# Softmax maxima taken as the second key half plus the rectified difference of the key halves, for the 48 slots ahead of the loop

## The diff under test

For the slots ahead of the loop, a maximum over both key halves is found as max(s1, s2) = s2 + max(s1 - s2, 0). Half of the differences of the two key halves is stacked as a third set of keys (kind "d", four stacks). For two of every four slots, TensorE now multiplies the queries by this difference and ScalarE writes the rectified result, times 2, to SBUF. For the other two slots VectorE adds that to the second half's scores in PSUM and reduces, in one instruction. Slots of the loop keep their reduction. The order of projections, stacks and value tiles around the slots changes, VectorE empties every other stack, and the first slot waits for ten stacks instead of twelve.

```diff
-PROJECT_ORDER = ((0, 2), (0, 0), (0, 1), (1, 2), (1, 0), (1, 1))
+PROJECT_ORDER = ((0, 2), (0, 0), (1, 2), (0, 1), (1, 0), (1, 1))
+PROJECT_BANKS = (0, 1, 1, 0, 1, 0)
+DIFFERENCE = len(PROJECT_ORDER)
...
-STACKS = ([("k", n, 0, u) for n in range(NCH) for u in range(UNITS)] +
-          [("q", n, m, j) for n in range(NCH) for m in range(KD) for j in range(TPC)])
-KEY_STACKS = NCH * UNITS
-EARLY_STACKS = KEY_STACKS + TPC
+STACKS = ([("k", 0, 0, u) for u in range(UNITS)] + [("q", 0, 0, j) for j in range(TPC)] +
+          [("d", 0, 0, 0), ("k", 1, 0, 0), ("k", 1, 0, 1), ("d", 0, 0, 1), ("k", 1, 0, 2), ("k", 1, 0, 3), ("d", 0, 0, 2), ("d", 0, 0, 3)] +
+          [("q", 0, 1, j) for j in range(TPC)] + [("q", 1, m, j) for m in range(KD) for j in range(TPC)])
+KEYS_STACKED = 14
+QUERIES_STACKED = (20, 28)
+EARLY_STACKS = 8
+AHEAD_STACKS = 10
+STACK_SLOT = {5: 10, 7: 11, 9: 12, 11: 13, 13: 14, 15: 15, 17: 16, 19: 17, 21: 18, 23: 19,
+              31: 20, 33: 21, 35: 22, 37: 23, 39: 24, 41: 25, 43: 26, 45: 27}
+PROJECT_SLOT = {25: 4, 28: 5}
+VALUE_SLOT = {30: 0, 32: 1, 34: 2, 36: 3, 38: 4, 40: 5, 42: 6, 44: 7}
+
+
+def compared(a):
+
+
+    return a < AHEAD
+
+
+def by_difference(a):
+    return compared(a) and a % 4 // 2 == 0
+
+
+DIFFERENCES = [sum(by_difference(b) for b in range(a + 1)) for a in range(NSLOTS)]
+REDUCED = [a + 1 - DIFFERENCES[a] for a in range(NSLOTS)]
...
-    by_dve = [t < EARLY_STACKS and t % 2 == 1 for t in range(len(STACKS))]
+    by_dve = [t % 2 == 1 for t in range(len(STACKS))]
...
+        KDIF = k.sb(ctx, "k_difference_stack", [P, UNITS, CH], F16)
+        DIF = k.sb(ctx, "k_difference", [P, CH], F32)
+        RL = k.sb(ctx, "positive_difference", [P, 3, CH], F32)
...
                 def project(i):
                     n, m = PROJECT_ORDER[i]
                     if i >= 2:
-                        pe.wait_ge(low_ready, i - 1)
+                        pe.wait_ge(low_ready, (2, 1, 3, 4)[i - 2])
+                    if i >= 3:
+                        pe.wait_ge(subtracted, 1)
                     for d in range(KD):
-                        mm = pe.matmul(PS[:, i % 2, :], WT[:, d, m * P:(m + 1) * P], XT[:, d, cols_at(n * CH, CH)],
+                        mm = pe.matmul(PS[:, PROJECT_BANKS[i], :], WT[:, d, m * P:(m + 1) * P], XT[:, d, cols_at(n * CH, CH)],
                                        start=(d == 0), stop=(d == 1))
                     mm.then_inc(projected, 1)
...
                 def stack(t):
                     kind, n, m, j = STACKS[t]
-                    i = PROJECT_ORDER.index((n, KD if kind == "k" else m))
-                    pe.wait_ge(low_ready, i + 1)
+                    if kind == "d":
+                        i = DIFFERENCE
+                        pe.wait_ge(difference_low, 1)
+                    else:
+                        i = PROJECT_ORDER.index((n, KD if kind == "k" else m))
+                        pe.wait_ge(low_ready, i + 1)
                     if before[t] is not None:
                         pe.wait_ge(stacked_dve if by_dve[before[t]] else stacked_act, nth[before[t]])
                     for part in range(SPLIT):
-                        mm = pe.matmul(PS[:, stack_bank[t], :], PK[:, kind == "k", part, j, :], PP[:, i, part, :],
+                        mm = pe.matmul(PS[:, stack_bank[t], :], PK[:, kind != "q", part, j, :], PP[:, i, part, :],
                                        start=(part == 0), stop=(part == SPLIT - 1))
                     mm.then_inc(stack_psum, 1)
 
...
-                    if held is not None:
-                        pe.wait_ge(consumed[held[0]], held[1] + 1)
+                    if held is not None and held[0] == "turned_out":
+                        pe.wait_ge(norm_done, held[1] + 1)
+                    elif held is not None and by_difference(held[1]):
+                        pe.wait_ge(rectified, DIFFERENCES[held[1]])
+                    elif held is not None:
+                        pe.wait_ge(max_done, REDUCED[held[1]])
                     return PS[:, bank, :]
...
                 def maxima(a):
                     p, j, half, e = a // MSLOTS, a % MSLOTS // 4, a % 4 // 2, a % 2
-                    if a % MSLOTS == 0:
-                        stacks_done(pe, max(KEY_STACKS + p, EARLY_STACKS - 1))
-                    rows = slice(HALF * e, HALF * e + QROWS)
-                    pe.matmul(take("max", a), QS[rows, p, j * P:(j + 1) * P],
-                              KS[rows, (p // 2) % NKV, half * CH:(half + 1) * CH], start=True, stop=True).then_inc(a_ready, 1)
+                    if a == 0:
+                        stacks_done(pe, AHEAD_STACKS - 1)
+                    if a == 2 * MSLOTS:
+                        stacks_done(pe, AHEAD_STACKS + 1)
+                    if a == AHEAD:
+                        stacks_done(pe, len(STACKS) - 1)
+                    rows, unit = slice(HALF * e, HALF * e + QROWS), (p // 2) % NKV
+                    keys = KDIF[rows, unit, :] if by_difference(a) else KS[rows, unit, half * CH:(half + 1) * CH]
+                    pe.matmul(take("max", a), QS[rows, p, j * P:(j + 1) * P], keys, start=True, stop=True).then_inc(a_ready, 1)
...
                 project(1)
                 for d in range(KD):
                     norm.turn(pe, NCH - 1, d)
-                project(2)
-                norm.wait(pe, NCH - 1)
-                project(3)
                 for t in range(EARLY_STACKS):
                     stack(t)
-                late = {2: [lambda: project(4)], 5: [lambda: project(5)]}
-                for i in range(TPC):
-                    late[8 + i] = [lambda i=i: stack(EARLY_STACKS + i)]
-                    late[22 + i] = [lambda i=i: stack(EARLY_STACKS + TPC + i)]
-                    late[27 + i] = [lambda i=i: stack(EARLY_STACKS + 2 * TPC + i)]
-                for t in range(TT):
-                    late[12 + t] = [lambda t=t: values(t)]
+                norm.wait(pe, NCH - 1)
+                project(2)
+                project(3)
+                for t in range(EARLY_STACKS, AHEAD_STACKS):
+                    stack(t)
                 for a in range(AHEAD):
                     maxima(a)
-                    for job in late.get(a, ()):
-                        job()
+                    if a in PROJECT_SLOT:
+                        project(PROJECT_SLOT[a])
+                    if a in STACK_SLOT:
+                        stack(STACK_SLOT[a])
+                    if a in VALUE_SLOT:
+                        values(VALUE_SLOT[a])
...
+                def rectify(a):
+                    i = DIFFERENCES[a] - 1
+                    act.wait_ge(a_ready, a + 1)
+                    if i >= 3:
+                        earlier = DIFFERENCES.index(i - 2)
+                        act.wait_ge(max_done, REDUCED[earlier + 2])
+                    act.activation(RL[:, i % 3, :], PS[:, RING["max", a][0], :], ACT.Relu, scale=2.0).then_inc(rectified, 1)
...
                 act.wait_ge(rope.ready, 4)
                 high(0)
                 high(1)
+                act.wait_ge(low_ready, 1)
+                act.activation(DIF[:, :], PS[:, PROJECT_BANKS[0], :], ACT.Copy).then_inc(keys_copied, 1)
                 for d in range(KD):
                     norm.high(act, NCH - 1, d)
-                high(2)
-                high(3)
                 for t in range(0, EARLY_STACKS, 2):
                     empty(t)
-                high(4)
-                high(5)
-                for i in range(TPC):
-                    empty(EARLY_STACKS + i)
-                for i in range(2 * TPC):
-                    empty(EARLY_STACKS + TPC + i)
+                act.wait_ge(subtracted, 1)
+                act.activation(PP[:, DIFFERENCE, 0, :], DIF[:, :], ACT.Copy, scale=0.5).then_inc(difference_high, 1)
+                high(2)
+                empty(EARLY_STACKS)
+                high(3)
+                for a in range(AHEAD):
+                    if by_difference(a):
+                        rectify(a)
+                    if a - 1 in PROJECT_SLOT:
+                        high(PROJECT_SLOT[a - 1])
+                    if a - 2 in STACK_SLOT and not by_dve[STACK_SLOT[a - 2]]:
+                        empty(STACK_SLOT[a - 2])
...
                 def maxima(a):
                     p, j, half, e = a // MSLOTS, a % MSLOTS // 4, a % 4 // 2, a % 2
                     dve.wait_ge(a_ready, a + 1)
+                    if compared(a):
+                        i = DIFFERENCES[a - 2] - 1
+                        dve.wait_ge(rectified, i + 1)
+                        dve.tensor_tensor_reduce(RL[:, i % 3, :], PS[:, RING["max", a][0], :], RL[:, i % 3, :], 1.0, -3e38,
+                                                 ALU.add, ALU.max, M[:, p, cols_at(TPC * e + j, 1), half]).then_inc(max_done, 1)
+                        return
                     dve.tensor_reduce(M[:, p, cols_at(TPC * e + j, 1), half], PS[:, RING["max", a][0], :], X_AX,
                                       ALU.max).then_inc(max_done, 1)
...
```

(62 more changed lines are left out.)

## The computation

```python
scores = jnp.einsum('btkgd,bskd->bkgts', qg, k) * scale
mask = jnp.tril(jnp.ones((T, T), dtype=scores.dtype))
scores = scores + mask[None, None, None]
p = jax.nn.softmax(scores, axis=-1)
out = jnp.einsum('bkgts,bskd->btkgd', p, v).reshape(B, T, C)
```

## Baseline

| | |
|---|---|
| median of 3 runs | 670.57 us (670.16 to 672.84) |
| the profiled execution's own time | 670.52 us |
| span of its slowest core, the one shown | 668.5 us |
| spans of all cores | 661.3 to 668.5 us |
| TensorE busy | 552.3 us (83%) |
| VectorE busy | 462.9 us (69%) |
| ScalarE busy | 346.6 us (52%) |
| GpSimd busy | 195.1 us (29%) |

### Its profile

The page is one execution under the profiler, slowest core; times in us unless marked ns, Lnnn a source line. Parts: engine busy times, 40 slices in busy tenths (PEclk is TensorE's granted clock), DMA queues, the critical chain, the costliest instruction groups (busy, mean ns, idle before and its releaser), DMA issues. The chain is left out here.

```text
span 668.5 us, 9351 instructions; the slowest of 8 cores (661.3 to 668.5 us)
## 1 busy us (share of the span) xinstructions
PE 552.3 (83%) x3286; PEld 248.7 (37%) x3302; DVE 462.9 (69%) x923; ACT 346.6 (52%) x516; POOL 195.1 (29%) x207
## 2 busy tenths in 40 slices
PE   0588879779999999999997569989698949899956
PEld 0334445533212221222231435545454534343335
DVE  3479997758699999999922367998676643462234
ACT  0656543333236777777778154543265604477624
POOL 1107765240014632222233000673045550000003
PEclk9699999889559999999999789999999959889979
DMA  8480000000000000000000000000000000000000
GB/s 234 130 257 1 1 0 1 0 25 19 0 9 1 2 0 2 0 2 2 1 0 1 1 0 1 1 1 0 1 1 0 1 0 1 0 17 1 1 1 16
DMA packets 8273, 12.35 MB, mean 18 GB/s; under 512 B 3700, under 2 KB 6324, under 8 KB 7972
## 3 DMA queue, kind: packets, MB, share of 16 engines
q1 hardware_dynamic: 7700, 11.24, 5.7%
q10 hardware_dynamic: 528, 0.52, 0.3%
HBM read 11.43 MB, written 0.26 MB: 17 GB/s over the span
## 5 line engine op out<-in xcount | busy, mean ns | idle before, releaser
L1462 DVE TENSOR_REDUCE maxima<-banks 128x1 f32<-128x512 f32 x256 | 160.1, 680 | 11.3 <-PE banks L1315 10.8
L1439 ACT ACTIVATE pt<-banks 128x1024 f32<-128x1024 f32 x128 | 124.2, 1022 | 45.4 <-PE banks L1331 45.4
L1315 PE MATMUL banks<-k_stack,q_stack 48*128 48x512 f16 x256 | 91.2, 422 | 8.7 <-DVE maxima L1462 2.8
L611 PE MATMUL banks<-x_high,w 128*128 128x512 f16 x208 | 81.0, 389 | 6.8 <-DVE moe_s L696 5.0
L611 PE MATMUL banks<-x_low,w 128*128 128x512 f16 x208 | 80.6, 388 | 0.0
L1344 PE MATMUL banks<-pt,v_aug 128*32 128x512 f32 x512 | 69.1, 611 | 5.6 <-POOL pt L1557 4.6
L633 PE MATMUL banks<-w,moe_h_halves 128*128 128x256 bf16 x416 | 55.4, 277 | 16.2 <-DVE moe_h_halves L701 13.1
L1331 PE MATMUL banks<-q_stack,k_stack 58*128 58x512 f16 x256 | 67.7, 392 | 0.7 <-ACT pt L1439 0.6
L1315 PEld LDWEIGHTS banks<-k_stack,q_stack 48*128 48x128 f16 x256 | 19.8, 95 | 112.5 <-DVE maxima L1462 98.3
L678 ACT ACTIVATE moe_s<-banks 128x512 f32<-128x512 f32 x52 | 30.7, 595 | 49.6 <-PE banks L611 49.6
L1557 POOL TENSOR_TENSOR pt<-pt,mask_factor 128x512 f32<-128x512 f32 x32 | 40.5, 1265 | 44.3 <-ACT pt L1439 44.3
(11 more groups left out here) (312 smaller groups left out, 884.2 us busy)
## 6 DMA issues: line engine op xcount, KB each, us to landing
w<-in_w SPq DMA_DIRECT2D x3, 832.0 KB, 9.0
w_gate_up<-in_w_gate_up SPq DMA_DIRECT2D x1, 2048.0 KB, 10.8
q_stack<-max_rows SPq DMA_DIRECT2D x128, 0.5 KB
w_proj<-in_w_proj SPq DMA_DIRECT2D x1, 1024.0 KB, 15.0
x<-in_x SPq DMA_DIRECT2D x1, 512.0 KB, 7.8
x<-in_x ACTq DMA_DIRECT2D x1, 512.0 KB, 8.5
wqk<-in_wqk SPq DMA_DIRECT2D x1, 512.0 KB, 10.9
copies<-in_copies SPq DMA_DIRECT2D x1, 512.0 KB, 6.6
```

What stands on the lines that cost most here:

```text
L611: mm = pe.matmul(PS[:, bank, :], w[:, d, cols], src[:, d, n * CH:(n + 1) * CH], start=(d == 0 and q == 0), stop=(d == 1 and q == 1))
L1315: pe.matmul(take("max", a), QS[rows, p, j * P:(j + 1) * P], KS[rows, (p // 2) % NKV, half * CH:(half + 1) * CH], start=True, stop=True).th ...
L1439: act.activation(PT[:, r % 2, heads, :], PS[:, heads, :], ACT.Exp).then_inc(exp_done, 1)
L1462: dve.tensor_reduce(M[:, p, cols_at(TPC * e + j, 1), half], PS[:, RING["max", a][0], :], X_AX, ALU.max).then_inc(max_done, 1)
```

## A guess before measuring

The stage before the loop (41.9 us) was taken as bound by VectorE until 165.4 us, then TensorE at 1.2 GHz. 670.6 - 11 (shorter stage) + 1 (later first maximum) = 660.6; predicted 660 us, range 654 to 671.

## On the chip

The edit saved 0.81% of the run time.

| | before | changed |
|---|---|---|
| median time | 670.57 us | 665.40 us |
| ratio to before | 1 | 0.9919, 95% interval 0.9900 to 0.9939 |
| slowest core's span, profiled | 668.5 us | 662.0 us |
| first exponential of the loop, mean of 8 cores | 192.5 us | 188.1 us |
| first slot to first exponential, mean of 8 cores | 40.7 us | 36.0 us |

The kernel is 0.8% faster, 5.2 us where 10.6 were forecast. The gain lies ahead of the loop: that stage became 4.7 us shorter on average, and the loop's first exponential comes 4.4 us earlier. The loop keeps its length (170.3 us from first to last exponential on the slowest core before, 170.6 after). In some runs, whatever the kernel, the cores of one die have a lower granted clock and longer spans; the ratios, and the times given for the last experiment, leave those runs out.

What follows compares the result with a forecast made beforehand.

Steps and rivals of the forecast that it cites:

- right sign: Whole kernel: forecast to become faster, 660 us from 670.6, with chances faster 0.66, same 0.18, slower 0.16.
- the first two of these limits: Stage before the loop: VectorE nearly full until 165.4 us, then TensorE sets the pace at 1.2 GHz.
- The step on VectorE: Stage before the loop: 48 reductions go, 24 combined passes and nine stack copies come, 8.4 us less VectorE work.
- The step on the clock: Stage before the loop: value tiles alternate with stacks, so full clock for most of it; the gain hangs on this.
- The reason given for the clock: Stage before the loop: the granted clock fell where the eight value tiles followed one another, one per slot.
- The mis-sized term: Stage from first maximum to the loop's first exponential: about 31 us at full clock, 11 us less than before.
- hand-offs: Stage before the loop: hand-offs through three banks bring it from TensorE's about 29 us to about 31.
- The added price of the longer way to the first maximum: Ahead of the first maximum: subtract, split and stack give 1 us back.
- The rival: Stage before the loop: clock falls early, stays at 1.2 GHz, 12 added matmuls cost 6 us; about 676 us, slower 0.16.

Runs made afterwards that it cites:

- the last experiment: The changed kernel with its eight value tiles in a row and the last eight stacks in a row behind them: 678.02, 679.80 and 685.71 us, ratio 1.0154.

## Review

### Why the forecast had the right sign and twice the gain

**The cause of the gain.** The change was forecast to be faster because VectorE loses half of its passes while TensorE keeps the full clock. It became 5.2 us faster, but for another reason: it also moved TensorE's side jobs, the stacks and value tiles, from runs to places between the slots. With all 48 reductions put back (and the late stack copies back on ScalarE), and the new order kept, the kernel took 665.93 us instead of 665.40 (each beside its own runs of before, 0.9927 and 0.9919). With only the jobs spread in the old kernel it took 666.24 us (0.9933). So the order is worth about 4.5 to 5 us by itself, and in that order the rectified difference nothing that these runs can tell from zero. The stage says the same: from the first slot to the first exponential the eight cores took 40.7 us on average before, 36.0 in the changed kernel, 36.9 with the reductions put back and 35.7 with only the jobs spread. The forecast used the new order only to keep the clock up, so that the sign came out right was partly luck. What the combined passes would do in the old order was not tried.

**Why the order pays.** In the old kernel the stage went from one limit to the other. In the runs of value tiles and stacks TensorE was full and VectorE busy 3.06 us of 6.00 and 8.28 of 13.00; behind them VectorE was full, 7.00 of 7.00, and TensorE did 12 matmuls there, where 13.00 us of the run of stacks had 30. The stage was the sum of the longer parts. With the jobs spread in the old kernel both work at once: VectorE was busy 23.21 us of 27.10 while TensorE was full. The forecast named the first two of these limits, VectorE and then TensorE, and left out that VectorE was the limit again at the end; what spreading the jobs is worth by itself had no term in it.

**The step on VectorE.** The forecast took 8.4 us off VectorE's work in the stage. That was right as work, 33.0 us busy before and 25.0 after, on the slowest core of each. It was wrong as time: in the new order the saved microseconds came back as idle ones. With the reductions put back VectorE was busy 32.8 us of a stage of 36.6, idle for 3.8; with the combined passes it was busy 25.0 of 37.4, idle for 12.4, and 11.0 us of that was waiting for TensorE in front of these passes. The price of a pass was fine: 690 ns measured, 744 assumed. The Trainium skill ("VectorE: DVE Perf Modes", Rules for kernel authors) calls tensor_reduce the slowest operation of VectorE and advises, where it is on a hot path, to consider restructuring. Here putting the reductions back cost 0.5 us by the medians, less than the uncertainty of the runs, as the stage did not wait for VectorE alone.

**The step on the clock.** The forecast said that the gain hangs on the full clock. Five of eight cores did keep 2.4 GHz from 154 to 182 us, as forecast, and the other three lost it from about 154 to 162 us; their stage took 37.4 us instead of 34.9, from the third slot's matmul to the first exponential. In the kernel's time the difference is smaller: the five cores had spans of 658.7 to 661.1 us, the three of 661.6 to 662.0. But the gain does not hang on the clock: with the jobs spread in the old kernel, the slowest core stayed at 1.2 GHz for 27 us and its stage, from the first maximum to the first exponential, was 36.6 us instead of 41.9. The reason given for the clock failed too, that it falls where value tiles follow one another. With the jobs spread it fell on all eight cores when a single tile had run, and on the three cores of the changed kernel it fell some 17 us before the first tile.

**The size.** The mis-sized term is the length of the stage, forecast at 31 us. At the full clock it was 34.9 us, and 37.4 on the slowest core, which lost the clock early. At the full clock TensorE was busy for 30.9 us instead of the 29 assumed, and stood idle for about 4 where the forecast had 2 for hand-offs; 3.0 of them were one wait at the end, for the last stack copy. Moving that wait gave a first exponential 2 us earlier and no time that can be measured (665.77 us), as VectorE, which is nearly full in the loop, came to the loop's first slot only 0.7 us earlier. The added price of the longer way to the first maximum, 1 us by the forecast, was 0.3 us on average (first slot at 152.1 us instead of 151.8).

**The rival.** The forecast's slow case, 676 us with a clock that falls early, stays at 1.2 GHz and leaves TensorE as the limit, did not come: on the three cores on which the clock fell early it was back after some 7 us. But with the value tiles and stacks of the changed kernel put in rows, the clock fell in the row of tiles on all cores and the kernel was 1.5% slower than before, with the same passes. That run mixes the clock with new waits for copies.

**Left open.** What makes the clock fall in this stage stays open. The five cores that left the stage early also took up to 2 us longer from the last exponential to the end (303.1 us on core 0, 301.1 on core 1); before the change that way already took 300.8 to 302.8 us. The clock was lower there on core 0, 0.79 against 1.00 on core 1 from 362 to 370 us; whether that is the cause wasn't tried.

### What to carry to other kernels

Where two engines take turns at being the limit, compare what each has to do over the whole stage with the stage's length. Here VectorE had 33.0 us of work in 41.9, and spreading the side jobs evenly closed about half of that gap (32.2 us of work in 36.6) without new arithmetic. A change that both lightens an engine and reorders work must be split before its gain is put down to either; two runs did that here. Idle time in front of a loop is worth only what the loop's slowest engine gets of it: here an exponential 2 us earlier gave nothing.

### What the runs showed of the hardware

A TensorE whose records show no gap may still be held at 1.2 GHz: 27.10 of 27.10 us were listed as busy at a granted clock of 0.50 in the old kernel with its jobs spread. The Trainium skill ("TensorE: Matmul & The Clock Gate", What's actually happening) describes two states, with the lower one as the default that activity releases. The rows agree on the two levels, 0.50 and 1.00, but in that window TensorE was listed as busy throughout and stayed at the lower one. So the level has to be read from the granted clock and not from the time that TensorE is listed as busy.

The combined add and maximum is listed as a custom instruction of 690 ns and a second one of 84 ns that reads the accumulator, together 0.77 us. These are two passes of the changed kernel on core 0:

```profile
152.47 0.69 DVE L1523 CUSTOM_DVE_ANT_0 positive_difference<-banks,positive_difference 128x512 f32<-128x512 f32 x1 [0.49 <-ACT positive_difference L1458]
153.08 0.08 DVE L1523 DVE_READ_ACCUMULATOR2_ANT maxima<- 128x1 f32 x1
153.08 0.69 DVE L1523 CUSTOM_DVE_ANT_0 positive_difference<-banks,positive_difference 128x512 f32<-128x512 f32 x1
```

One pass follows the other after 0.61 us, so that a combined pass costs VectorE as much as one reduction (two in a row are listed with 1.29 us in the old kernel), of which it replaces two.
